# A two-pass graph kernel: means added later, sums cleared by ScalarE, extents later, and a compare that reads PSUM

## The edit

- The node phase's means get homes of their own (in `okey`, `ol` and `key`, which are free there) in place of two tiles used in turn. GpSimd adds only the last chunk's mean ahead of its gathers, and the other six behind them.
- ScalarE clears `acc`, a chunk of columns at a time, between its copies of the node phase, in place of one clear by GpSimd.
- VectorE takes the extents of the groups of edges in the first chunk of the second pass, in place of ahead of it; the two steps that follow from them move too.
- In the second pass, `match_gathered` reads its row of column numbers from PSUM (f32), where VectorE has copied it, in place of SBUF (f16).

```diff
+        iota_win_ps = psum[:, 3, 0:WIN]
...
         def nbr(c):
-            return [t0, t3][c % 2][:, :, :]
+            if c == NC - 1:
+                return t0[:, :, :]
+            words = C * D
+            home = [okey_all[:, 0:4 * words].bitcast(F32), ol_all[:, 0:4 * words].bitcast(F32),
+                    key[:, GTILES:GTILES + 2 * words]][c // 2]
+            return home[:, c % 2 * words:(c % 2 + 1) * words].rearrange("p (c f) -> p c f", c=C)
...
             gather_x(0)
-            for c in range(NC):
-                pool.wait_ge(node1.copied, c + 1)
-                pool.wait_ge(s_twice, c + 1)
+
+            def add_mean(c):
                 nc.gpsimd.tensor_tensor(x_of(c), x_of(c), nbr(c), ALU.add).then_inc(s_half, 1)
-            pool.wait_ge(node1.turned, NC)
-            nc.gpsimd.memset(acc[:, :], 0.0).then_inc(s_cleared, 1)
+
+            pool.wait_ge(s_twice, NC)
+            pool.wait_ge(node1.copied, NC)
+            add_mean(NC - 1)
             gather_x(1)
+            for c in range(NC - 1):
+                add_mean(c)
...
-                if isinstance(c, int) and c == 1:
+                if isinstance(c, int) and c == 2:
                     turn_ext()
...
+            def clear_sums(c):
+
+                cols = acc[:, c * CN:(c + 1) * CN if c < NC - 1 else AW]
+                act.wait_ge(node1.turned, c + 1)
+                nc.scalar.copy(cols, iota[0:DA, 0:1].to_broadcast([DA, cols.shape[1]])).then_inc(s_cleared, 1)
+
             for c in range(NC):
                 act.wait_ge(node1.copied, c + 1)
                 nc.scalar.copy(x3_of(c, 0), nbr(c)).then_inc(split2.top, 1)
+                if c:
+                    clear_sums(c - 1)
                 act.wait_ge(split2.rest, c + 1)
                 nc.scalar.copy(x3_of(c, 1), rests[c % 2][:, :, :]).then_inc(split2.mid, 1)
+            clear_sums(NC - 1)
...
-                nc.vector.tensor_tensor(dst_hot[k], iota_lo[:, 0:WIN].unsqueeze(1).to_broadcast([P, GT, WIN]),
+                nc.vector.tensor_tensor(dst_hot[k], columns.unsqueeze(1).to_broadcast([P, GT, WIN]),
                                         keys.unsqueeze(2).to_broadcast([P, GT, WIN]), ALU.is_equal)\
                     .then_inc(gath.hot, 1)
...
-                if c >= 2:
-                    dve.wait_ge(s_half, c - 1)
                 nc.vector.tensor_tensor(nbr(c), sums[:, :, 0:D], per_feature(inv), ALU.mult).then_inc(node1.copied, 1)
...
-            dve.wait_ge(s_cleared, 1)
+            dve.wait_ge(s_cleared, NC)
+            nc.vector.tensor_copy(iota_win_ps, iota[:, 0:WIN]).then_inc(s_in_psum, 1)
+            dve.wait_ge(s_in_psum, 1)
...
                 if turn is not None and k < GB:
-                    match_gathered(turn, i, k)
+                    match_gathered(turn, i, k, iota_win_ps)
...
                 if isinstance(c, int) and c == SLABS - 1:
-                    dve.wait_ge(s_half, NC)
-                if isinstance(c, int) and c == 1:
+                    dve.wait_ge(s_half, 1)
+                if isinstance(c, int) and c == 0:
+                    extents()
+                if isinstance(c, int) and c == 2:
                     extents_across()
...
             dve.wait_ge(gath.added, 2 * GTURNS + 1)
+            dve.wait_ge(s_half, NC)
             wide_pairs(count2)
```

More of the change, by code:

```diff
@@ L130, in bass_gnn @@
         okey_all = okey[:, :, :].rearrange("p s n -> p (s n)")
+        ol_all = ol[:, :, :, :].rearrange("p s t n -> p (s t n)")
         x3 = sb("x3", [P, NT, 3, XS], BF16)
@@ L1194, in copy_keys, with match_gathered @@
                 nc.vector.tensor_copy(key_now[:, parity, :], key[:, bass.ds(c * CT + GTILES, CT)]).then_inc(key_copied, 1)
-            def match_gathered(turn, i, k):
+            def match_gathered(turn, i, k, columns):
                 dve.wait_ge(gath.used, turn * GB + k + 1)
                 keys = key[:, bass.ds((i - 1) * CT + k * GT, GT)]
-                nc.vector.tensor_tensor(dst_hot[k], iota_lo[:, 0:WIN].unsqueeze(1).to_broadcast([P, GT, WIN]),
+                nc.vector.tensor_tensor(dst_hot[k], columns.unsqueeze(1).to_broadcast([P, GT, WIN]),
                                         keys.unsqueeze(2).to_broadcast([P, GT, WIN]), ALU.is_equal)\
@@ L1263, in count_chunk @@
                     if q == 0 and turn is not None and k < GB:
-                        match_gathered(turn, i, k)
+                        match_gathered(turn, i, k, iota_lo[:, 0:WIN])
                     if q == 6 and turn is not None and k == GB - 1:
@@ L1367, in _, with extents @@
             nc.vector.tensor_scalar(inv_deg[:, :], inv_deg[:, :], 0.5, None, ALU.mult).then_inc(s_inv, 1)
-            dve.wait_ge(s_cleared, 1)
+            dve.wait_ge(s_cleared, NC)
+            nc.vector.tensor_copy(iota_win_ps, iota[:, 0:WIN]).then_inc(s_in_psum, 1)
+            dve.wait_ge(s_in_psum, 1)
             groups8 = dst_f.rearrange("p (g t) -> p g t", t=GT)
             ext_pieces = [(way, a, min(NG, a + P)) for way in range(2) for a in range(0, NG, P)]
-            nc.vector.tensor_reduce(ext[:, 0, :], groups8, AX_X, ALU.max)
-            nc.vector.tensor_reduce(ext[:, 1, :], groups8, AX_X, ALU.min, negate=True).then_inc(s_ext, 1)
+            def extents():
+                nc.vector.tensor_reduce(ext[:, 0, :], groups8, AX_X, ALU.max)
+                nc.vector.tensor_reduce(ext[:, 1, :], groups8, AX_X, ALU.min, negate=True).then_inc(s_ext, 1)
             def extents_across():
@@ L1494, in _ @@
             nc.vector.tensor_copy(w_gate2_ps, w_gate2_sb[:, :]).then_inc(s_in_psum, 1)
-            dve.wait_ge(s_in_psum, 2)
+            dve.wait_ge(s_in_psum, 3)
             over_tiles = iota_ps.unsqueeze(1).to_broadcast([P, GT, W])
```

## The computation

```python
def mean_agg(x):
    msg_sum = segment_sum(x[src], dst, num_segments=N)
    return msg_sum * inv_deg                  # inv_deg = 1 / max(degree, 1)
neigh1 = mean_agg(h)
neigh2 = mean_agg(neigh1)
return 0.5 * neigh1 + 0.5 * neigh2            # x = layernorm(x + this)
...
edge_input = concat([x[src], edge_attr])
messages = gelu(edge_input @ mW1 + mb1) @ mW2 + mb2
gates = sigmoid(gelu(edge_input @ gW1 + gb1) @ gW2 + gb2)
aggregated = segment_sum(messages * gates, dst)
update = gelu(concat([x, aggregated]) @ uW1 + ub1) @ uW2 + ub2
return layernorm(layernorm(x + update) * ln_g + ln_b)
```

## The kernel as it stood

| | us |
|---|---|
| profiled execution, device time | 3407.49 |
| its span | 3405.7 |
| last sum of the first pass is added (VectorE, L1241) | 768.83 |
| bottom part of the last chunk of means is ready (VectorE, L1354) | 801.41 |
| GpSimd's clear of `acc` (L601), start and length | 798.95, 5.43 |
| VectorE's two extents (L1373, L1374), start of the first, lengths | 804.41, 1.84 and 1.82 |
| last gather of the second pass ends (GpSimd, L589) | 1184.68 |
| last sum of the second pass is added (VectorE, L1241) | 1221.62 |
| first gather of the edge pass starts (GpSimd, L626) | 1284.91 |
| busy from 870 to 1183 us: TensorE, VectorE, GpSimd | 290.09, 91.09, 240.18 |

### One profiled run, no edit

One profiled execution on the slowest core, in us unless ns is written; L12 is line 12 of the kernel. 1 busy time (PEld: TensorE's weight loads), 2 busy tenths in 40 slices (PEclk: granted clock), 3 DMA queues, 4 the chain that ended last, 5 costly groups with the idle time before them and its releaser, 6 DMA issues. The chain is left out here.

```text
span 3405.7 us, 53318 instructions
## 1 busy us (share of the span) xinstructions
PE 2502.6 (73%) x15506; PEld 2120.0 (62%) x15507; DVE 2095.2 (62%) x4641; ACT 820.5 (24%) x1119; POOL 2294.1 (67%) x2263
## 2 busy tenths in 40 slices
PE   2999999997999975666666666666666666666665
PEld 1777777775777765656566565656656656565653
DVE  8999999986332254555555555555555555555557
ACT  2555555551000021121212121212121212112111
POOL 4665565506777716777777777777777777777755
PEclk6999999998999986776777767777677776867767
DMA  4644444416877723333333333333333333333321
GB/s 97 204 165 155 164 172 166 153 68 202 278 258 262 260 69 89 91 93 91 93 92 93 91 93 91 93 91 93 91 93 92 93 92 93 92 92 93 91 69 29
DMA packets 206842, 416.29 MB, mean 122 GB/s; under 512 B 76543, under 2 KB 158016, under 8 KB 193482
## 3 DMA queue, kind: packets, MB, share of 16 engines
q0 software_dynamic: 105024, 201.96, 23.2%
q1 hardware_dynamic: 101770, 213.75, 17.8%
HBM read 317.44 MB, written 98.09 MB: 122 GB/s over the span
## 5 line engine op out<-in xcount | busy, mean ns | idle before, releaser
L626 POOL DMA_INDIRECT room<-hidden_table,idx x1612 | 1525.5, 946 | 505.3 <-issue 490.8
L911 PE MATMUL psum<-w_edge_sb,ea_sb 128*128 128x192 f32 x3232 | 999.8, 496 | 520.2 <-DVE room L1557 518.7
L911 PEld LDWEIGHTS psum<-w_edge_sb,ea_sb 128*128 128x128 f32 x3232 | 923.2, 308 | 548.9 <-DVE room L1557 533.0
L710 PE MATMUL psum<-x,room 128*128 128x291 bf16 (+1 forms) x5488 | 767.4, 289 | 11.4 <-DVE x L1354 11.4
L1557 DVE TENSOR_TENSOR room<-room,psum 128x768 f32<-128x768 f32 x404 | 367.4, 951 | 657.7 <-DMA room<-hidden_table,idx 646.9
L589 POOL DMA_INDIRECT room<-x_table,row_index x480 | 541.1, 1127 | 299.8 <-issue 176.6
L1021 ACT ACTIVATE room<-room 128x768 f32<-128x768 f32 x404 | 340.6, 843 | 1401.4 <-DVE room L1557 1397.3
L710 PEld LDWEIGHTS psum<-x,room 128*128 128x128 f16 x5488 | 536.0, 98 | 171.7 <-DVE x L1354 12.9
L892 PE MATMUL psum<-room 128*97 128x64 f32 x3224 | 319.7, 253 | 199.0 <-DVE room L1578 198.9
L892 PEld LDWEIGHTS psum<-room 128*97 128x97 f32 x3224 | 296.4, 168 | 270.3 <-issue 207.2
L992 ACT CAST room<-psum 128x784 f16<-128x784 f32 x448 | 361.8, 812 | 355.8 <-PE psum L703 355.3
(11 more groups left out here) (177 smaller groups left out, 1187.5 us busy)
## 6 DMA issues: line engine op xcount, KB each, us to landing
counts<-room SPq DMA_DIRECT2D x52, 1568.0 KB, 5.2
room<-counts SPq DMA_DIRECT2D x52, 1568.0 KB
ea_sb<-in_ea SPq DMA_DIRECT2D x202, 128.0 KB
room<-hidden_table,idx POOLq DMA_INDIRECT x1612
room<-x_table,row_index POOLq DMA_INDIRECT x480
hidden_table<-room SPq DMA_DIRECT2D x7, 672.0 KB, 3.5
x_table<-x SPq DMA_DIRECT2D x1, 3601.5 KB, 23.7
x_table<-x SPq DMA_DIRECT2D x7, 514.5 KB, 4.9
```

Of the source, the lines that this page charges most:

```text
L626: pool.indirect_dma_start(hid[:, k, t, 0:D2], None, hidden_table, bass.IndirectOffsetOnAxis(ap=idx[:, k, t:t + 1].bitcast(U32), axis=0),). ...
L710: mm = nc.tensor.matmul(psum[0:CW, bank, 0:3 * width], slab[:, t * CW:(t + 1) * CW], x3[:, t, :, 0:width], start=(t == 0), stop=(t == NT - 1))
L911: mm = nc.tensor.matmul(pre_ps[h][:, t, :], ea_sb[:, k, h * P:h * P + P], w_edge_sb[:, t, :], start=True, stop=True)
```

## Expected

The prediction took GpSimd's line of gathers to bound the second pass; 4.8 us from an earlier first gather plus 16.6 from their pace made 21.4 us, to 3379 us, range 3372 to 3392.

## Measured

Faster: a run takes 0.56% less time than it did.

Four runs of the changed kernel give a median of 3380.42 us (3378.50 to 3386.97), four of the kernel before 3400.79 us (3398.96 to 3402.44). The ratio is 0.9944, with a 95% interval of 0.9926 to 0.9961: faster, by about 20 us.

| stretch of the profiled execution | before, us | after, us | difference |
|---|---|---|---|
| start, to the start of the last sum of the first pass | 768.83 | 770.18 | +1.35 |
| from there to the start of the second pass's first gather | 38.90 | 32.36 | -6.54 |
| from there to the end of its last gather (288 gathers) | 376.95 | 360.75 | -16.20 |
| from there to the end of the pass's last sum | 36.94 | 36.82 | -0.12 |
| from there to the first gather of the edge pass | 63.29 | 61.70 | -1.59 |

What follows compares the result with a forecast made beforehand.

Steps and rivals of the forecast that it cites:

- What sets the end of the second pass: Second pass: GpSimd issues 288 gathers without a pause, 31.5 us a turn against TensorE's 28.8; five chunks of matmuls follow.
- the gathers' pace: Second pass: with the compare reading from PSUM, gathers averaging 993 and 1081 ns should take 0.95 us, saving 16.6 us.
- The share of the compare when undone alone: Second pass, column numbers back in SBUF: gathers return to about 1000 ns, 16 us more; f16 about 3396.5 us, f32 some 3396.
- The start of the gathers: Node phase before the second pass: moving six of seven GpSimd adds behind the gathers brings the first gather 4.8 us earlier.
- The 6: Node phase: without GpSimd's add beside VectorE's subtraction, about 1.1 us less in each of six chunks, 6 us.
- The 1.2: Node phase: the third chunk's transposes, behind matmuls at low clock, give about 1.2 us back.
- Clear, extents, late adds: ScalarE's clears (0.9 us each) fit its pauses; extents leave VectorE's way; late adds, 10 to 13 us, end before the last chunks.

## Afterwards

### Why the prediction was right

**What sets the end of the second pass: right.** The prediction said that GpSimd's unbroken line of gathers sets it, with five chunks of matmuls behind the last rows. In the traces before and after, GpSimd waits only for its own issuing in the middle of the pass, the stretch behind the last gather is the same (36.94 and 36.82 us), and TensorE can begin the pass 6.7 us later at no cost, as a run with GpSimd's clear and the early extents put back showed.

**The main cause, the gathers' pace: right, and close in size.** The prediction expected the gathers that the compare slows to come down to the pace of the edge pass (946 ns), 16.6 us in all; the 288 gathers took 360.75 us in place of 376.95, 16.2 less, and the means in the middle of the pass, 993 and 1081 ns before for its two groups, became 949 and 948 ns. With only the compare's column numbers put back into SBUF, a ratio of 0.9975 to the kernel before was left of the 0.9944, and the gathers took 372.79 us (f16) and 373.59 us (f32). With the adds alone put back they kept their pace (360.28 us), and so they did with the clear and the extents put back (359.86 us). So the faster line of gathers comes from the compare's input in PSUM, not from its number format and not from the other parts of the change. The compare did not get faster: it takes 1.09 us in each of the kernels. The Trainium skill, "SBUF — State Buffer", section "Who interferes with whom", says that a VectorE instruction with two inputs in SBUF contends with a GpSimd instruction that reads SBUF, and that one with at most one input there does not, outside certain fast modes. The traces agree: 24 gathers were held before, and after the change none, of 30 that start within a compare. In the same section the Trainium skill infers that VectorE's `tensor_tensor` (the compare is one) does not hold up the descriptors of a DMA that GpSimd issues. For these indirect DMAs the measurement differs, with gathers of 1.05 to 1.86 us beside such compares, and decides.

**The share of the compare when undone alone: expected too large.** With the column numbers put back into SBUF, about 16 us were expected back, in f16 and in f32; the gathers lost 12.0 and 12.8 us. A held gather ends 0.82 us after the compare does, so its loss depends on where it starts within the compare. In the kernel before 24 gathers were caught for 0.70 us each, with f16 put back 23 for 0.55, with f32 put back 21 for 0.64. What moved the gathers against the compares is not shown; with one trace of each kernel, how much of the 16.2 us another alignment would have left stays open too.

**The start of the gathers: the mechanism right, two terms mis-sized.** The prediction took 6 us out of the node phase (about 1.1 from each of six chunks, which would be 6.6) and gave 1.2 back for the transposes of a third chunk behind matmuls at low clock, 4.8 in all. Measured from the last sum of the first pass, the first gather came 6.54 us sooner. The 6 were 7.1: from one chunk's mean to the next it took 3.62 us once and about 4.15 five times before, and 2.88 us after, but for one step. The 1.2 were 0.2: that step, from the third mean to the fourth, took 3.08 us, since the transposes behind those matmuls were done at 781.28 us, 0.06 after the subtraction that VectorE ran meanwhile (781.22). The table's store took 0.3 us more (from the last bottom part to the first gather 6.32 us before, 6.65 after). That the 1.2 came out so small is partly chance: with GpSimd's clear and the early extents put back, the same step took 3.95 us, 1.1 more than the 2.88. There the granted clock was 0.50 (TensorE's 1.2 GHz level) until some 13 us behind the first pass's last sum, as in the kernel before; in the changed kernel it rose to 1.00 (the 2.4 GHz level) some 10 us behind it, while TensorE was at those matmuls. What made it rise sooner is not shown. With only the adds put back into the node phase, the first gather came 6.88 us later again and VectorE's subtraction went from 0.86 to 2.13 us: the adds are what held it.

**Clear, extents, late adds: right to count them as nothing.** With GpSimd's clear and the early extents put back the ratio was 0.9935 beside 0.9944, with overlapping intervals; the first gather came as soon (32.19 and 32.36 us behind the last sum), though the table's store was 1.15 us quicker there and made up for the longer node phase. The late adds ran from 1163.31 to 1172.7 us, and the pass ended 27 us later.

**The sum.** 21.4 us were predicted and 20.4 measured. That it is so close is partly luck: the two stretches gave 22.7 us in the traces, 1.3 more than forecast, and the parts of the kernel that the change does not touch gave about 2 back. That is within their differences: from the edge pass's first gather to the end, where all six kernels run the same code, the six traces took 2116.8 to 2123.4 us.

### What to carry to other kernels

Where GpSimd issues gathers in an unbroken line, look at the spread of their durations, not at their median: the 24 of 1.14 to 1.86 us among many of 0.95 were worth 16 us here, and the timeline shows VectorE's compare beside each of them. Such an operation, with both inputs in SBUF, can be made harmless by keeping the small constant one in PSUM; this compare took 1.09 us either way. GpSimd's work that nobody waits for belongs behind the work that sets the pace, and out of stretches in which VectorE sets it; a clear or a reduction off that path can stay where it is. Still faster gathers would bring little more here, as an estimate: in the middle of the changed kernel's pass TensorE waited for rows only 13.5 us in 305.

### What the runs showed of the hardware that was not expected

The hold follows a pattern that is sharper than expected. In the three kernels whose compare reads both inputs from SBUF, 68 gathers took longer than 1.04 us; all started 0.05 to 0.86 us into a compare and ended 0.81 to 0.83 us after its end (for example 951.80 and 952.62 in the kernel before, 874.26 and 875.08 with f16 put back, 830.63 and 831.45 with f32). Five gathers that started at most 0.04 us into the compare went free in 0.94 or 0.95 us, and there the compare took 1.12 to 1.17 us in place of 1.09.

GpSimd holds VectorE too. In the kernel before, VectorE's small product of 128x49 (`inv_deg`) took 3.03 us beside GpSimd's clear and ended 0.04 us after it (804.42 and 804.38); in the changed kernel it took 0.18. And GpSimd's late adds held one of VectorE's small operations from 0.27 to 3.06 us, as these rows of the changed kernel's timeline show; it cost nothing, since the chunk's matmuls that VectorE's next sums needed ended at 1172.47 us and those sums began at 1172.74; TensorE's chunks went on at 6.26 us.

```profile
1169.57 3.16 POOL L605 TENSOR_TENSOR x_nm<-x_nm,key 128x672 f32<-128x672 f32 x2
1169.75 3.06 DVE L1245 TENSOR_SCALAR place<-iota,place_key 128x112 f32<-128x112 f32 x1
```
